# The last unit of a graph network kernel in two halves, its norm and bias on VectorE, with plain stores

## The chip, the cores and the metric

The kernel runs on one core of a Trainium2 chip. The metric is the time of one execution on the device, in microseconds, as the median of the runs shown. TensorE multiplies matrices, VectorE, ScalarE and GpSimd do elementwise work, SyncE (SP) issues DMAs. Each engine works its own instruction list in order and meets the others at semaphores.

## The reference

For each of 128 graphs of 128 nodes with 256 features, the reference computes (cut to what matters):

```python
h = relu(layernorm(x))
x = x + L0(h, adj)                  # one attention layer with top-16; this sum is "x1" in the kernel
h = relu(layernorm(x))
for l in range(3):                  # three attention layers with a feed-forward part each
    agg = softmax(mask(leaky(si + sj + b))) @ h
    h = layernorm(h + agg, g1[l], beta1[l])
    ff = gelu(h @ W1[l] + b1[l]) @ W2[l] + b2[l]
    h = layernorm(h + ff, g2[l], beta2[l])
return x + h
```

Everything is in float32. A layernorm subtracts the mean and multiplies by the inverse root of variance + 1e-5; then gamma (`g2`) and beta (`beta2`).

## The kernel before, in words

The 128 graphs are taken in 32 groups (NG) of four (G); the 128 nodes are the partitions, and a tile holds the four graphs side by side. A unit is one layer l of one group k. The 96 units are sorted by L*k + (L+1)*l (`UNITS`, line 67), so that three groups are under way at once in different layers; the last unit of all is layer 2 of group 31. `seq(k, l)` is a unit's place in this order, and most semaphores are counted by it. The order on every engine is written out by hand in three parts, `opening`, an `iteration` that is repeated 22 times, and `closing`; all that is changed lies in closing, apart from the helper `y_seq`, which without fused units in its list is the same as `seq`.

A unit's feed-forward part has eight chunks m of the 1024 hidden columns. For each chunk TensorE computes `mm1` (line 3030), ScalarE the gelu into A and a rounded copy `a_hi` (lines 1059 and 1072), VectorE (odd m, line 2329) or GpSimd (even m, line 499) the rest `a_lo`, and TensorE `mm2` (line 3047): for each of four graphs three matmuls, high by high, high by low and low by high, twelve in all (lines 3065 to 3067). They add up over the chunks in two PSUM banks: `ps_ff[0]` holds graphs 0 and 1, `ps_ff[1]` graphs 2 and 3. A gelu waits until `mm2` three chunks earlier has freed its buffer.

After the last chunk VectorE adds both banks to H, which already holds the scaled and biased input of the residual (`y_sum`, line 2338, the adds at 2346), and takes the moments of the four graphs (`moments`, lines 2105 to 2117: four bn_stats at 2111, four bn_aggr at 2116). GpSimd turns them into scale and offset (`coefs`, line 439: variance plus eps at 444, minus mean at 445, power -0.5 at 447, their product at 449). ScalarE normalises each graph (`norm`, line 1079, the activation at 1083). GpSimd multiplies by gamma and adds beta, each in two calls over two graphs (`y_scale`, lines 508 to 514, and `y_bias`, 516 to 530), and for layer 2 issues one DMA of 512 KB that adds H to the output in memory (`add_out`, line 532, the issue at 539). The output already holds x1 there: SP stored it when it was made (`store_x1`, line 313), and `add_out` waits for that. H of layer 2 is free for the next group only when this DMA has landed: `h_scale` (line 473, the multiply at 486) waits for `out_added`.

In closing, GpSimd's list around the change is: `add_out` of group 30 (line 1026); then the scale and bias of the residual and the `a_lo` of chunks 0, 2, 4, 6 of the last unit; then `y_coefs`, `y_scale`, `y_bias` and `add_out` of the last unit (line 1040). VectorE's ends with four `a_low`, `y_sum` and `y_moments` (line 3020), ScalarE's with the last `y_norm` (2076), TensorE's with `mm2` of chunks 4 to 7 (3980 to 3983).

Of the kernel before, what the change touches and what calls it, by code (L numbers as in the profile page):

```python
# [12 lines left out]
P = 128  # L13
D = 256
# [50 lines left out]


UNITS = sorted(((k, l) for k in range(NG) for l in range(L)), key=lambda u: L * u[0] + (L + 1) * u[1])

def seq(k, l):


    if isinstance(k, At):
        return k * L + ((L + 1) * l - L)
    return UNITS.index((k, l))

# [7 lines left out]
def before_last(k, l):  # L85


    return seq(k, l) - 1 if isinstance(k, At) else max(seq(k, l) - 1, 0)


def ht_at(k, l):
# [36 lines left out]
def build_program(nc, x, adj, W0, a0, attn_w, attn_b, W1, b1, W2, b2, g1, be1, g2, be2, out):  # L128
    ctx = ExitStack()
    with ctx:  # L130
# [82 lines left out]
        for name in (  # L213
            "cols_in", "rows_in", "wij_in", "w0_in", "w0_hi_made", "w0_split", "a0_in", "wa_summed", "wa_turned", "wa_made", "w1_hi_made", "bb_made", "w1_biased", "b1_made", "w1_split", "w2_hi_made", "w2_split",
            "const_made", "ident_zero", "hold_vector", "hold_sync", "hold_pool",
            "adj_in", "mask_parked", "mask_made", "adj_sum", "x1_out", "out_added",
            "xst_six", "xst_mv", "xst_ve", "xst_rstd", "xst_nmr", "x_norm",
            "e0_made", "e0_turned", "z_leaky", "z_masked", "z_maxed", "z_exped",
            "z_rden_made", "z_top1", "z_rest", "z_top2", "z_kept", "z_turned", "pt0_made", "z_mixed", "mix_hi_made", "mix_split", "z_agg",
            "z_out_made", "elu_exped", "elu_plus", "elu_minus", "x1_made",  # L220
            "rst_six", "rst_mv", "rst_ve", "rst_rstd", "rst_nmr",
            "sij_made", "sib_made", "sj_turned", "scores_leaky", "masked", "maxed", "exped", "rden_made", "p_turned", "pt_made",
            "agg_made", "y1_made",
            "hst_six", "hst_mv", "hst_ve", "hst_rstd", "hst_nmr", "h_norm", "h_turned", "ht_hi_made", "ht_split",
            "mm1_made", "gelu_made", "a_hi_made", "a_lo_gpsimd", "a_lo_vector", "mm2_made",
            "y_made", "yst_six", "yst_mv", "yst_ve", "yst_rstd", "yst_nmr", "y_norm", "y_final",
        ):
            s[name] = sem(name)
        s_yscaled = [sem(f"y_scaled{l}") for l in range(L)]
# [29 lines left out]
        def _(sp):  # L259
# [53 lines left out]
            def store_x1(k):  # L313
                if not here(k):
                    return
                sp.wait_ge(s["x1_made"], value(k * 2 + 2))
                settle(sp, s["hold_sync"], k * 2 + 2)
                sp.dma_start(out_g[value(k)], x1[:]).then_inc(s["x1_out"], 16)

            def load_mask(k, l):  # L320
                if not here(k):
# [75 lines left out]
            def closing():  # L397
                park_mask(NG - 3)
                load_adj(NG - 2)
                load_mask(NG - 4, 0)  # L400
                load_mask(NG - 5, 1)
                load_mask(NG - 6, 2)
                store_x1(NG - 4)
                load_mask(NG - 3, 0)
                park_mask(NG - 2)
                load_mask(NG - 4, 1)
                load_x(NG - 1)
                store_x1(NG - 3)
                load_adj(NG - 1)
                load_mask(NG - 5, 2)  # L410
                load_mask(NG - 2, 0)
                park_mask(NG - 1)
                load_mask(NG - 3, 1)
                store_x1(NG - 2)
                load_mask(NG - 4, 2)
                load_mask(NG - 1, 0)
                load_mask(NG - 2, 1)
                load_mask(NG - 3, 2)
                store_x1(NG - 1)
                load_mask(NG - 1, 1)  # L420
                load_mask(NG - 2, 2)
                load_mask(NG - 1, 2)

            schedule(opening, iteration, closing, sp)
            sp.wait_ge(s["out_added"], 16 * NG)
            sp.wait_ge(s["x1_out"], 16 * NG)


        @block.gpsimd
        def _(pool):  # L430
# [37 lines left out]
            def y_coefs(k, l):  # L468
                if not here(k):
                    return  # L470
                coefs("y", seq(k, l), s["y_norm"])

            def h_scale(k, l, half):
                if not here(k):
# [33 lines left out]
            def y_scale(k, l, half):  # L508
                if not here(k):
                    return  # L510
                two = slice(2 * half, 2 * half + 2)
                pool.wait_ge(s["y_norm"], value(seq(k, l) + 1))
                pool.tensor_tensor(H[:, l, two], H[:, l, two], g2_row[:, l:l + 1, :].to_broadcast([P, 2, D]),  # L513
                                   ALU.mult).then_inc(s_yscaled[l], 1)

            def y_bias(k, l, half):
                if not here(k):
                    return
                two = slice(2 * half, 2 * half + 2)
                pool.wait_ge(s_yscaled[l], value(k * 2 + half + 1))  # L520
                bias = be2_row[:, l:l + 1, :].to_broadcast([P, 2, D])
                if l == L - 1:
                    pool.tensor_tensor(H[:, l, two], H[:, l, two], bias, ALU.add).then_inc(s["y_final"], 1)
                    return
                if peeled(k, 0) and l == 0:
                    pool.wait_ge(s["w1_split"], L)
                if not peeled(k, 0):
                    pool.wait_ge(s["h_turned"], value(earlier(k, l + 1) * 2))
                    pool.wait_ge(s_scaled[l + 1], value(k * 2))
                pool.tensor_tensor(X[:, l + 1, two], H[:, l, two], bias, ALU.add).then_inc(s_x[l + 1], 1)  # L530

            def add_out(k):
                if not here(k):
# [301 lines left out]
            def closing():  # L835
# [188 lines left out]
                y_scale(NG - 2, 2, 1)  # L1024
                y_bias(NG - 2, 2, 1)
                add_out(NG - 2)
                h_scale(NG - 1, 2, 0)
                h_bias(NG - 1, 2, 0)
                a_low(NG - 1, 2, 0)
# [2 lines left out]
                a_low(NG - 1, 2, 2)  # L1032
                a_low(NG - 1, 2, 4)
                a_low(NG - 1, 2, 6)
                y_coefs(NG - 1, 2)
                y_scale(NG - 1, 2, 0)
                y_scale(NG - 1, 2, 1)
                y_bias(NG - 1, 2, 0)
                y_bias(NG - 1, 2, 1)
                add_out(NG - 1)  # L1040

            schedule(opening, iteration, closing, pool)

# [2 lines left out]
        def _(act):  # L1046
# [39 lines left out]
            def y_norm(k, l):  # L1086
                if not here(k):
                    return
                norm("y", seq(k, l), lambda g: H[:, l, g], lambda g: H[:, l, g], ACT.Identity, s["y_norm"])

            def h_norm(k, l):
                if not here(k):
# [542 lines left out]
            def closing():  # L1635
# [437 lines left out]
                a_high(NG - 1, 2, 6)  # L2073
                gelu(NG - 1, 2, 7)
                a_high(NG - 1, 2, 7)
                y_norm(NG - 1, 2)

            schedule(opening, iteration, closing, act)

# [2 lines left out]
        def _(dve):  # L2082
# [266 lines left out]
            def y_moments(k, l):  # L2349
                if not here(k):  # L2350
                    return
                n = seq(k, l)
                dve.wait_ge(s["y_made"], value(n + 1))
                moments("y", n, lambda g: H[:, l, g])

            def opening():
                x_moments(0)
# [370 lines left out]
            def closing():  # L2728
# [288 lines left out]
                a_low(NG - 1, 2, 3)  # L3017
                a_low(NG - 1, 2, 5)
                a_low(NG - 1, 2, 7)
                y_sum(NG - 1, 2)  # L3020
                y_moments(NG - 1, 2)

            schedule(opening, iteration, closing, dve)

# [2 lines left out]
        def _(pe):  # L3027
# [19 lines left out]
            def mm2(k, l, m):  # L3047
                if not here(k):
                    return
                n, at = seq(k, l), a_at(k, l, m)  # L3050
                if m == 0:
                    if peeled(k, 0):
                        pe.wait_ge(s["w2_split"], l + 1)
                    if peeled(k, 0) and l == 0:
                        pe.wait_ge(s["b1_made"], L)
                    if some(n):
                        pe.wait_ge(s["y_made"], value(n))
                if m in LOW_ON_VECTOR:
# [9 lines left out]
                last.then_inc(s["mm2_made"], 1)  # L3068

            def turn_sj(k, l):  # L3070
                if not here(k):
# [517 lines left out]
            def closing():  # L3589
# [388 lines left out]
                mm2(NG - 1, 2, 3)  # L3978
                mm1(NG - 1, 2, 7)
                mm2(NG - 1, 2, 4)  # L3980
                mm2(NG - 1, 2, 5)
                mm2(NG - 1, 2, 6)
                mm2(NG - 1, 2, 7)

            schedule(opening, iteration, closing, pe)

# [22 lines left out]
```

## Time and profile before

| | us |
|---|---|
| median of 3 runs (lowest, highest) | 2819.51 (2818.25, 2822.01) |
| profiled execution | 2820.53 |
| its span in the trace | 2818.1 |
| TensorE busy | 2712.6 |
| ScalarE, VectorE, GpSimd busy | 2328.5, 2302.2, 2082.3 |

The span runs from the first to the last recorded event; the profiled execution's own time also holds what lies around it. Times in the trace are microseconds from the span's start. Matmuls are pipelined, so the time from one to the next is shorter than the duration of one.

### The profile page before, as it was taken

What the parts mean: (1) busy time and instruction counts of PE and PEld (TensorE: products, weight loads), DVE (VectorE), ACT (ScalarE), POOL (GpSimd) and SP (SyncE); (2) the same over time, 40 slices, a digit from 0 to 9 for tenths busy, and PEclk for the clock granted to TensorE, in tenths of its full rate; (3) what the DMA queues carried; (4) which work ended last, traced back from release to release, by engine and by line L of the source; (5) the groups of instructions that cost most, each with busy time, mean ns of one, the idle gap of its engine ahead of it and who ended that gap; (6) DMA issues with size and microseconds to landing.
All of it is one profiled execution on the core that took longest, in us unless ns stands there. A gap on an engine that the chain in (4) does not pass through costs nothing.

```text
span 2818.1 us, 55394 instructions
## 1 busy us (share of the span) xinstructions
PE 2712.6 (96%) x17764; PEld 2441.1 (87%) x17764; DVE 2302.2 (82%) x7766; ACT 2328.5 (83%) x4808; POOL 2082.3 (74%) x2217
## 2 busy tenths in 40 slices
PE   5799999999999999999999999999999999999995
PEld 4688888889899999889999899999989998888884
DVE  6889878888888888888888888888888888887542
ACT  3788898888888888888888888888888888888763
POOL 1466777787777778877778777777877777877774
PEclk9899999999999999999999999999999999999997
DMA  5110110101110110110110111011111011010001
GB/s 167 47 29 22 36 31 28 35 9 35 34 35 27 35 25 19 35 35 28 35 35 9 35 35 35 27 35 22 22 35 35 28 36 33 14 22 20 11 10 15
DMA packets 96323, 88.64 MB, mean 31 GB/s; under 512 B 9120, under 2 KB 94368, under 8 KB 96032
## 3 DMA queue, kind: packets, MB, share of 16 engines
q1 hardware_dynamic: 79136, 68.32, 7.9%
q0 software_dynamic: 16896, 16.78, 4.6%
q8 instruction: 141, 2.31, 0.3%
q14 instruction: 150, 1.23, 0.1%
HBM read 47.34 MB, written 37.75 MB: 30 GB/s over the span
## 4 chain that ended last, share of the span: by engine, by line
PE 72%; POOL 9%; issue 7%; ACT 6%; DVE 4%; DMA 2%; SPq 0%; POOLq 0%; ACTq 0%; DVEq 0%
PE ps_ff L3065 10%; PE ps_mm L3042 10%; PE ps_mm L3044 9%; PE ps_ff L3066 9%; PE ps_ff L3067 9%; PE ps_mm L3043 9%; PE ps_ag L3100 5%; PE ps_ht L3112 2%; POOL a_lo L506 2%; PE ps L3164 2%; DMA out<-H 2%; POOL H L496 1%; PE ps_s L3088 1%; POOL H L513 1%; ACT X L1083 1%
## 5 line engine op out<-in xcount | busy, mean ns | idle before, releaser
L3065 PE MATMUL ps_ff<-w_hi,a_hi 128*128 128x256 f32 x3072 | 892.9, 291 | 12.6 <-POOL a_lo L506 5.9
L506 POOL TENSOR_TENSOR a_lo<-A,a_hi 128x512 fp32r<-128x512 f32 x384 | 527.3, 1373 | 482.6 <-ACT a_hi L1077 482.3
L3066 PE MATMUL ps_ff<-w_lo,a_hi 128*128 128x256 f32 x3072 | 855.2, 278 | 0.0
L3067 PE MATMUL ps_ff<-w_hi,a_lo 128*128 128x256 f32 x3072 | 854.6, 278 | 0.0
L1069 ACT ACTIVATE A<-ps_mm,b_col 128x512 f32<-128x512 f32 x768 | 517.3, 685 | 250.3 <-PE ps_ff L3067 140.7
L3042 PE MATMUL ps_mm<-ht_hi,w_hi 128*128 128x512 f32 x1536 | 625.7, 407 | 6.7 <-DVE ht_lo L2327 4.3
L3065 PEld LDWEIGHTS ps_ff<-w_hi,a_hi 128*128 128x128 f32 x3072 | 577.9, 188 | 50.6 <-issue 13.3
L3044 PE MATMUL ps_mm<-ht_lo,w_hi 128*128 128x512 f32 x1536 | 605.5, 394 | 0.0
L3043 PE MATMUL ps_mm<-ht_hi,w_lo 128*128 128x512 f32 x1536 | 603.6, 393 | 0.0
L3066 PEld LDWEIGHTS ps_ff<-w_lo,a_hi 128*128 128x128 f32 x3072 | 579.0, 188 | 12.1
L3067 PEld LDWEIGHTS ps_ff<-w_hi,a_lo 128*128 128x128 f32 x3072 | 579.0, 188 | 0.0
L2336 DVE TENSOR_TENSOR a_lo<-A,a_hi 128x512 fp32r<-128x512 f32 x384 | 385.6, 1004 | 133.5 <-ACT a_hi L1077 132.6
L1077 ACT ACTIVATE a_hi<-A 128x512 fp32r<-128x512 f32 x768 | 466.6, 629 | 4.7
L3044 PEld LDWEIGHTS ps_mm<-ht_lo,w_hi 128*128 128x128 f32 x1536 | 289.1, 188 | 62.8
L3042 PEld LDWEIGHTS ps_mm<-ht_hi,w_hi 128*128 128x128 f32 x1536 | 289.5, 189 | 57.1 <-ACT A L1069 9.8
L3043 PEld LDWEIGHTS ps_mm<-ht_hi,w_lo 128*128 128x128 f32 x1536 | 290.1, 189 | 42.6
L2268 DVE CUSTOM_DVE_ANT_0 junk<-X,wij_row 128x256 bf16<-128x256 f32 x768 | 281.0, 429 | 35.5 <-POOL X L530 29.8
L513 POOL TENSOR_TENSOR H<-H,g_row 128x512 f32<-128x512 f32 x192 | 266.6, 1401 | 54.3 <-ACT H L1083 54.3
L486 POOL TENSOR_TENSOR H<-X,g_row 128x512 f32<-128x512 f32 x192 | 267.1, 1394 | 23.7 <-DMA out<-H 15.7
L496 POOL TENSOR_TENSOR H<-H,bb_row 128x512 f32<-128x512 f32 x192 | 273.8, 1428 | 0.3
L1083 ACT ACTIVATE H<-H,st_y_nmr,st_y_rstd 128x256 f32<-128x256 f32 x384 | 199.3, 592 | 44.6 <-POOL st_y_nmr L449 44.5
L2327 DVE TENSOR_TENSOR ht_lo<-ps_ht,ht_hi 128x512 fp32r<-128x512 f32 x192 | 131.5, 685 | 102.9 <-ACT ht_hi L1149 102.9
(120 smaller groups left out, 5320.8 us busy)
## 6 DMA issues: line engine op xcount, KB each, us to landing
xr<-in_x SPq DMA_DIRECT2D x32, 512.0 KB, 4.0
out<-x SPq DMA_DIRECT2D x32, 512.0 KB, 4.8
out<-H POOLq DMA_DIRECT2D x32, 512.0 KB, 6.1
mask_in<-mask_park SPq DMA_DIRECT2D x96, 128.0 KB, 4.0
adj_sb<-in_adj SPq DMA_DIRECT2D x32, 256.0 KB, 4.4
mask_park<-mask_out SPq DMA_DIRECT2D x32, 128.0 KB, 3.9
X<-in_L_gnn_W SPq DMA_DIRECT2D x3, 1024.0 KB, 5.2
H<-in_L_gnn_W SPq DMA_DIRECT2D x3, 1024.0 KB, 8.6
```

Of the source, the lines that this page charges most:

```text
L496: pool.tensor_tensor(H[:, l, two], H[:, l, two], bb_row[:, l:l + 1, :].to_broadcast([P, 2, D]), ALU.add).then_inc(s_res[l], 1)
L506: pool.tensor_tensor(a_lo[:, at], A[:, at], a_hi[:, at].bitcast(F32), ALU.subtract).then_inc(s["a_lo_gpsimd"], 1)
L513: pool.tensor_tensor(H[:, l, two], H[:, l, two], g2_row[:, l:l + 1, :].to_broadcast([P, 2, D]), ALU.mult).then_inc(s_yscaled[l], 1)
L1069: act.activation(A[:, a_at(k, l, m)], ps_mm[m % 2][:], ACT.Gelu, bias=b1_col[:, l, m:m + 1]).then_inc(s["gelu_made"], 1)
L1077: act.activation(a_hi[:, at], A[:, at], ACT.Copy).then_inc(s["a_hi_made"], 1)
L2336: tt(a_lo[:, at], A[:, at], a_hi[:, at].bitcast(F32), ALU.subtract).then_inc(s["a_lo_vector"], 1)
L3042: pe.matmul(ps_mm[m % 2][:], w1_hi[:, l, d, cols], ht_hi[:, ht_at(k, l), d], start=(d == 0), stop=False)
L3043: pe.matmul(ps_mm[m % 2][:], w1_lo[:, l, d, cols], ht_hi[:, ht_at(k, l), d], start=False, stop=False)
L3044: last = pe.matmul(ps_mm[m % 2][:], w1_hi[:, l, d, cols], ht_lo[:, ht_at(k, l), d], start=False, stop=(d == DC - 1))
L3065: pe.matmul(out_g, a_hi[:, at, cols], w2_hi[:, l, m], start=first, stop=False, skip_group_check=True)
L3066: pe.matmul(out_g, a_hi[:, at, cols], w2_lo[:, l, m], start=False, stop=False, skip_group_check=True)
L3067: last = pe.matmul(out_g, a_lo[:, at, cols], w2_hi[:, l, m], start=False, stop=final, skip_group_check=True)
```

## The change: what it does

- TensorE: chunks 5, 6 and 7 of the last unit are split by graphs. First the six matmuls of graphs 0 and 1 for chunks 5, 6, 7, then those of graphs 2 and 3.
- VectorE: for each half in turn the sum, two bn_stats, two bn_aggr, then (H - mean) * gamma and, when GpSimd's rstd and the x1 of the half are there, H * rstd + x1, each as one instruction a graph. The second half's steps stand after the first half's.
- GpSimd: beta2 of layer 2 is added to x1 of the last group on chip, in two instructions that stand before the last unit's `h_scale`. The last unit's coefficients are only variance + eps and power -0.5, for two graphs at a time. The product with -mean, gamma, beta and the last accumulating DMA go. ScalarE's last `y_norm` goes.
- SP: x1 of the last group is no longer stored. Two plain stores of 256 KB, one a half, write H to the output at the end.

```diff
+            def last_store(k, half):
+                sp.wait_ge(s["last_final"], half + 1)
+                two = slice(2 * half, 2 * half + 2)
+                sp.dma_start(out_g[k][:, two], H[:, L - 1][:, two]).then_inc(s["last_out"], 16)
...
-                store_x1(NG - 1)
...
+                last_store(NG - 1, 0)
+                last_store(NG - 1, 1)
...
-            sp.wait_ge(s["out_added"], 16 * NG)
-            sp.wait_ge(s["x1_out"], 16 * NG)
+            sp.wait_ge(s["out_added"], 16 * (NG - 1))
+            sp.wait_ge(s["x1_out"], 16 * (NG - 1))
+            sp.wait_ge(s["last_out"], 32)
...
+            def x1_bias(k, half):
+                two = slice(2 * half, 2 * half + 2)
+                pool.wait_ge(s_x[0], ready(k, 0))
+                pool.tensor_tensor(x1[:, two], x1[:, two], be2_row[:, L - 1:L, :].to_broadcast([P, 2, D]),
+                                   ALU.add).then_inc(s["x1_biased"], 1)
+
+            def last_rstd(k, half):
+                st, two = stats["x"], slice(2 * half, 2 * half + 2)
+                pool.wait_ge(s["last_mv"], half + 1)
+                pool.tensor_tensor(st["ve"][:, two], st["mv"][:, two, 1], eps_col[:, 0:2], ALU.add).then_inc(s["last_ve"], 1)
+                pool.wait_ge(s["last_ve"], half + 1)
+                pool.tensor_tensor(st["rstd"][:, two], st["ve"][:, two], minus_half[:, 0:2], ALU.pow).then_inc(s["last_rstd"], 1)
...
                 add_out(NG - 2)
+                x1_bias(NG - 1, 0)
+                x1_bias(NG - 1, 1)
                 h_scale(NG - 1, 2, 0)
...
                 a_low(NG - 1, 2, 6)
-                y_coefs(NG - 1, 2)
-                y_scale(NG - 1, 2, 0)
-                y_scale(NG - 1, 2, 1)
-                y_bias(NG - 1, 2, 0)
-                y_bias(NG - 1, 2, 1)
-                add_out(NG - 1)
+                last_rstd(NG - 1, 0)
+                last_rstd(NG - 1, 1)
...
-                y_norm(NG - 1, 2)
...
+            def last_sum(k, half):
+                two = slice(2 * half, 2 * half + 2)
+                dve.wait_ge(s_res[L - 1], k * 2 + half + 1)
+                dve.wait_ge(s["last_mm2"], half + 1)
+                tt(flat(H[:, L - 1][:, two]), ps_ff[half][:], flat(H[:, L - 1][:, two]), ALU.add).then_inc(s["last_made"], 1)
+
+            def last_moments(k, half):
+                ...
+                for g in two:
+                    last = dve.bn_stats(st["six"][:, g], H[:, L - 1][:, g])
+                ...
+                for g in two:
+                    last = dve.bn_aggr(st["mv"][:, g], st["six"][:, g])
+                last.then_inc(s["last_mv"], 1)
+
+            def last_norm(k, half):
+                st, two = stats["x"], slice(2 * half, 2 * half + 2)
+                dve.wait_ge(s["last_mv"], half + 1)
+                for g in range(2 * half, 2 * half + 2):
+                    last = stt(out=H[:, L - 1][:, g], in0=H[:, L - 1][:, g], scalar=st["mv"][:, g, 0:1], in1=g2_row[:, L - 1],
+                               op0=ALU.subtract, op1=ALU.mult)
+                last.then_inc(s["last_scaled"], 1)
+                dve.wait_ge(s["last_rstd"], half + 1)
+                dve.wait_ge(s["last_scaled"], half + 1)
+                dve.wait_ge(s["x1_biased"], half + 1)
+                for g in range(2 * half, 2 * half + 2):
+                    last = stt(out=H[:, L - 1][:, g], in0=H[:, L - 1][:, g], scalar=st["rstd"][:, g:g + 1], in1=x1[:, g],
+                               op0=ALU.mult, op1=ALU.add)
+                last.then_inc(s["last_final"], 1)
...
-                y_sum(NG - 1, 2)
-                y_moments(NG - 1, 2)
+                last_sum(NG - 1, 0)
+                last_moments(NG - 1, 0)
+                last_norm(NG - 1, 0)
+                last_sum(NG - 1, 1)
+                last_moments(NG - 1, 1)
+                last_norm(NG - 1, 1)
...
+            def mm2_half(k, l, m, half):
+                ...        # waits for a_lo of chunk m as mm2 does
+                for g in range(2 * half, 2 * half + 2):
+                    ...    # the three matmuls of mm2 for this graph
+                if m == MC - 1:
+                    last.then_inc(s["last_mm2"], 1)
...
                 mm2(NG - 1, 2, 4)
-                mm2(NG - 1, 2, 5)
-                mm2(NG - 1, 2, 6)
-                mm2(NG - 1, 2, 7)
+                mm2_half(NG - 1, 2, 5, 0)
+                mm2_half(NG - 1, 2, 6, 0)
+                mm2_half(NG - 1, 2, 7, 0)
+                mm2_half(NG - 1, 2, 5, 1)
+                mm2_half(NG - 1, 2, 6, 1)
+                mm2_half(NG - 1, 2, 7, 1)
```

## Rows read from the trace of the kernel before

**Rows 1.** The page's first line: the span.
```profile
span 2818.1 us, 55394 instructions
```
**Rows 2.** Chain of waits, last 20 us: start us, us, what.
```profile
2799.86 0.69 DVE H L2346
...
2811.66 1.37 POOLq L130
```
**Rows 3.** Timeline after the last matmul: start us, us, engine, line, operation, tiles, count.
```profile
2798.87 0.28 PE L3067 MATMUL ps_ff<-w_hi,a_lo 128*128 128x256 f32 x1
2799.25 1.29 DVE L2346 TENSOR_TENSOR H<-ps_ff,H 128x512 f32<-128x512 f32 x2 [2.01 <-PE ps_ff L3067]
2800.58 1.41 DVE L2111 BATCH_NORM_STATS2 st_y_six<-H 128x6 f32<-128x256 f32 x4
2802.02 0.38 DVE L2116 BATCH_NORM_AGGREGATE st_y_mv<-st_y_six 128x2 f32<-128x6 f32 x4
2802.48 0.20 POOL L444 TENSOR_TENSOR st_y_ve<-st_y_mv,eps_col 128x4 f32<-128x4 f32 x1 [6.97 <-DVE st_y_mv L2116]
...
2802.91 1.03 POOL L447 TENSOR_TENSOR st_y_rstd<-st_y_ve,minus_half 128x4 f32<-128x4 f32 x1
...
2804.25 2.07 ACT L1083 ACTIVATE H<-H,st_y_nmr,st_y_rstd 128x256 f32<-128x256 f32 x4 [7.73 <-POOL st_y_nmr L449]
2806.40 2.48 POOL L513 TENSOR_TENSOR H<-H,g_row 128x512 f32<-128x512 f32 x2 [2.18 <-ACT H L1083]
...
2811.68 1.35 POOL L539 DMA_DIRECT2D out<-H  x1 [0.37 <-POOL H L523]
```
**Rows 4.** DMA issues, 2805 us to the end: count, KB, us to landing.
```profile
out<-H POOLq DMA_DIRECT2D x1, 512.0 KB, 6.0
```
**Rows 5.** Timeline of the last chunks' supply, and TensorE's first matmul of chunk 5.
```profile
2794.21 1.29 POOL L506 TENSOR_TENSOR a_lo<-A,a_hi 128x512 fp32r<-128x512 f32 x1 [4.20 <-ACT a_hi L1077]
...
2794.90 0.28 PE L3065 MATMUL ps_ff<-w_hi,a_hi 128*128 128x256 f32 x1
...
2795.16 0.69 ACT L1069 ACTIVATE A<-ps_mm,b_col 128x512 f32<-128x512 f32 x1 [1.03 <-PE ps_ff L3067]
...
2796.55 0.69 DVE L2336 TENSOR_TENSOR a_lo<-A,a_hi 128x512 fp32r<-128x512 f32 x1 [2.21 <-ACT a_hi L1077]
```
**Rows 6.** Timeline: TensorE after a VectorE result.
```profile
2773.78 0.69 DVE L2327 TENSOR_TENSOR ht_lo<-ps_ht,ht_hi 128x512 fp32r<-128x512 f32 x1 [1.90 <-ACT ht_hi L1149]
2774.52 0.80 PE L3042 MATMUL ps_mm<-ht_hi,w_hi 128*128 128x512 f32 x1 [1.41 <-DVE ht_lo L2327]
```
**Rows 7.** Timeline: GpSimd's coefficients beside two-input work of VectorE.
```profile
2690.73 0.66 DVE L2336 TENSOR_TENSOR a_lo<-A,a_hi 128x512 fp32r<-128x512 f32 x1
2690.89 0.56 POOL L444 TENSOR_TENSOR st_h_ve<-st_h_mv,eps_col 128x4 f32<-128x4 f32 x1 [0.58 <-DVE st_h_mv L2116]
...
2691.66 0.42 DVE L2268 CUSTOM_DVE_ANT_0 junk<-X,wij_row 128x256 bf16<-128x256 f32 x1
2691.87 1.08 POOL L447 TENSOR_TENSOR st_h_rstd<-st_h_ve,minus_half 128x4 f32<-128x4 f32 x1
...
2692.00 0.42 DVE L2268 CUSTOM_DVE_ANT_0 junk<-X,wij_row 128x256 bf16<-128x256 f32 x1
```
**Rows 8.** Timeline: two VectorE operations of the pair's kind, one input in PSUM.
```profile
2558.47 0.84 DVE L2311 SCALAR_TENSOR_TENSOR X<-ps_ag,a_rden,X 128x256 f32<-128x256 f32 x2
```
**Rows 9.** DMA issues around 2556 us and around 2461 us: lone plain stores from SP.
```profile
out<-x SPq DMA_DIRECT2D x1, 512.0 KB, 3.6
...
mask_park<-mask_out SPq DMA_DIRECT2D x1, 128.0 KB, 1.7
```
**Rows 10.** Timeline, GpSimd: the scale behind group 30's accumulating DMA.
```profile
2779.34 1.29 POOL L486 TENSOR_TENSOR H<-X,g_row 128x512 f32<-128x512 f32 x1 [5.19 <-DMA out<-H]
```
**Rows 11.** Busy time by stretch: stretch, length, PE, PEld, DVE, ACT, POOL busy, PEclk, DMA share, GB/s.
```profile
2774.50:2777.20 2.70, 2.68 (x6) 2.15 (x7) 0.00 (x0) 0.54 (x1) 0.00 (x0) 0.50 1.03 113
2783.80:2799.50 15.70, 15.30 (x114) 14.40 (x114) 2.33 (x4) 6.16 (x10) 6.27 (x5) 1.00 0.00 0
```

More of the change, by code:

```diff
@@ L67 @@
 UNITS = sorted(((k, l) for k in range(NG) for l in range(L)), key=lambda u: L * u[0] + (L + 1) * u[1])
+LAST = UNITS[-1]
+FUSED = []
 def seq(k, l):
@@ L88, in before_last, with y_seq @@
     return seq(k, l) - 1 if isinstance(k, At) else max(seq(k, l) - 1, 0)
+def y_seq(k, l):
+    return seq(k, l) - sum(seq(*u) < seq(k, l) for u in FUSED)
 def ht_at(k, l):
@@ L226, in build_program @@
             "y_made", "yst_six", "yst_mv", "yst_ve", "yst_rstd", "yst_nmr", "y_norm", "y_final",
+            "x1_biased", "last_mm2", "last_made", "last_six", "last_mv", "last_ve", "last_rstd", "last_scaled", "last_final", "last_out",
         ):
@@ L470, in y_coefs @@
                     return
-                coefs("y", seq(k, l), s["y_norm"])
+                coefs("y", y_seq(k, l), s["y_norm"])
             def h_scale(k, l, half):
@@ L511, in y_scale @@
                 two = slice(2 * half, 2 * half + 2)
-                pool.wait_ge(s["y_norm"], value(seq(k, l) + 1))
+                pool.wait_ge(s["y_norm"], value(y_seq(k, l) + 1))
                 pool.tensor_tensor(H[:, l, two], H[:, l, two], g2_row[:, l:l + 1, :].to_broadcast([P, 2, D]),
@@ L1088, in y_norm @@
                     return
-                norm("y", seq(k, l), lambda g: H[:, l, g], lambda g: H[:, l, g], ACT.Identity, s["y_norm"])
+                norm("y", y_seq(k, l), lambda g: H[:, l, g], lambda g: H[:, l, g], ACT.Identity, s["y_norm"])
             def h_norm(k, l):
@@ L2351, in y_moments @@
                     return
-                n = seq(k, l)
-                dve.wait_ge(s["y_made"], value(n + 1))
-                moments("y", n, lambda g: H[:, l, g])
+                dve.wait_ge(s["y_made"], value(seq(k, l) + 1))
+                moments("y", y_seq(k, l), lambda g: H[:, l, g])
+            def last_sum(k, half):
[4 more added lines that the diff above has]
+            def last_moments(k, half):
+                st, two = stats["x"], range(2 * half, 2 * half + 2)
+                dve.wait_ge(s["last_made"], half + 1)
+                dve.wait_ge(s["x_norm"], k + 1)
+                for g in two:
+                    last = dve.bn_stats(st["six"][:, g], H[:, L - 1][:, g])
+                last.then_inc(s["last_six"], 1)
+                dve.wait_ge(s["last_six"], half + 1)
+                for g in two:
[15 more added lines that the diff above has]
+                last.then_inc(s["last_final"], 1)
             def opening():
@@ L3068, in mm2 @@
                 last.then_inc(s["mm2_made"], 1)
+            def mm2_half(k, l, m, half):
+                n, at = seq(k, l), a_at(k, l, m)
+                if m in LOW_ON_VECTOR:
+                    pe.wait_ge(s["a_lo_vector"], n * len(LOW_ON_VECTOR) + LOW_ON_VECTOR.index(m) + 1)
+                else:
+                    pe.wait_ge(s["a_lo_gpsimd"], n * len(LOW_ON_GPSIMD) + LOW_ON_GPSIMD.index(m) + 1)
+                for g in range(2 * half, 2 * half + 2):
+                    out_g, cols = ps_ff[half][:, g % 2 * D:(g % 2 + 1) * D], slice(g * P, (g + 1) * P)
+                    final = m == MC - 1 and g % 2 == 1
+                    pe.matmul(out_g, a_hi[:, at, cols], w2_hi[:, l, m], start=False, stop=False, skip_group_check=True)
+                    pe.matmul(out_g, a_hi[:, at, cols], w2_lo[:, l, m], start=False, stop=False, skip_group_check=True)
+                    last = pe.matmul(out_g, a_lo[:, at, cols], w2_hi[:, l, m], start=False, stop=final, skip_group_check=True)
+                if m == MC - 1:
+                    last.then_inc(s["last_mm2"], 1)
             def turn_sj(k, l):
```

## The prediction, made blind

> **What bounds the kernel now.** I read the shares of the page first, then the chain of waits backwards from its end, then the timeline of the last 45 us engine by engine. The span is 2818.1 us [rows 1] inside an execution of 2820.53 us, so 2.43 us lie outside it; that execution was 1.02 us over the median of 2819.51. TensorE is busy 96% of the span, so almost everywhere what matters is what TensorE does; the change touches none of that, because it alters only the last of the 96 units. After the last matmul the picture is another: TensorE has nothing left, and the chain runs once through every other engine. The reader is to see one relay without overlap in [rows 2, 3]: last matmul issued 2798.87, VectorE starts 2799.25 (0.38 us later), two sums of 0.69, statistics 1.41, aggregation 0.38, GpSimd's coefficients 2802.48 to 2804.2, ScalarE's four normalisations 2804.25 to 2806.3, GpSimd's scale and bias 2806.40 to 2811.3, and the issue of the accumulating DMA at 2811.68. It lands 6.0 us later [rows 4], at 2817.68, and the span ends 0.42 us after that. The relay from 2799.25 to the end is 18.85 us, and all of it is on the path. That is the pool from which this change can take.
>
> **Start of the first half.** The twelve matmuls of one product chunk are 0.113 us apart (chunk 5 starts 2794.90, and chunks 5 to 7, 36 matmuls, end with the one issued 2798.87) [rows 3, 5]. In the new order the first halves of chunks 5, 6, 7 come first. Half of 5 runs 2794.90 to 2795.58; half of 6 needs GpSimd's a_lo, finished 2794.21 + 1.29 = 2795.50, and so starts at about 2795.6 and is through at 2796.3. Half of 7 needs VectorE's a_lo, finished 2796.55 + 0.69 = 2797.24 [rows 5]. Nothing in the change speeds that: it hangs on the gelu of 2795.16, which waits for chunk 4. TensorE follows a VectorE result by 0.05 us (2774.47 to 2774.52) [rows 6], so half of 7 starts at 2797.29, and TensorE stands idle for 1.0 us that it did not lose before. Its sixth matmul is issued 5 x 0.113 later, at 2797.86, and VectorE can start 0.38 us after, at 2798.24. So halving the chunks gains only 1.0 us at the start. TensorE then has 18 matmuls left: the last one is issued 18 x 0.113 later, 2799.89, and is usable at 2800.27.
>
> **One half on VectorE.** Sum 0.69 [rows 2]; a handover to the next VectorE instruction 0.03 (2800.55 to 2800.58) [rows 2, 3]; two statistics, of four that take 1.41 with 0.41 for one alone, 0.74; 0.03; two aggregations, of four in 0.38, 0.23 [rows 3]. That is 1.72 to the moments. Then GpSimd's inverse root and VectorE's first pair (subtract mean, multiply by gamma) run side by side, and the second pair (times rstd, plus x1) waits for both.
> - A pair on operands of 128x256 in SBUF is not in the trace. Near it lie the two-input sums of products, 0.42 long and 0.34 apart [rows 7], which give 0.76, and the pair that reads PSUM, 0.84 [rows 8]. Below, it cannot be quicker than the two statistics' 0.74 by its element count. I take 0.76, the row with both inputs in SBUF; ends 0.74 and 0.88.
> - GpSimd: 0.08 until it starts after VectorE (2802.40 to 2802.48), the sum of eps 0.20, 0.08 to the power, then the power of 128x2. That of 128x4 took 1.03, a trivial 128x4 operation 0.20 [rows 3]. Half of the part over 0.20 gives 0.62; ends 0.20 and 1.03. 0.03 back to VectorE. Undisturbed this is 1.01 us.
> - It is not undisturbed. While VectorE ran an operation with two SBUF inputs from 2690.73 to 2691.39, GpSimd's small sum took 0.56 and ended 0.06 after it, where it takes 0.20 alone; the power beside such operations took 1.08, and VectorE's kept their 0.34 spacing [rows 7]. So here the sum of eps, ready at +0.08, ends 0.06 after the first operation of the pair (+0.03 + 0.42), at +0.51; the power, due at +0.59, is partly held by the second, which ends at +0.79. Between full holding (+0.79 + 0.62) and none (+0.59 + 0.62) with its handover I take 1.37 from moments to second pair; ends 0.82 (the pair alone is the limit) and 1.78 (power at 1.03).
> The Trainium skill, SBUF — State Buffer, section "SBUF: two separate sides", says that GpSimd and a VectorE operation with two SBUF inputs take a shared port pair by an exclusive lock for the whole instruction, and the loser blocks fully. The trace agrees for the small sum (0.56 for 0.20), not for the power (1.08 and no delay of VectorE); with the rule throughout, 1.37 would be 1.50 and the sum 0.26 us more.
> One half: 1.72 + 1.37 + 0.76 = 3.85 us. The second half's products are usable at 2800.27 while VectorE is busy with the first until 2798.24 + 3.85 = 2802.09, so the second starts there with 1.8 us to spare, and VectorE is the bound: 2798.24 + 2 x 3.85 = 2805.94. Before, bias was finished at 2811.3. Taking ScalarE out, GpSimd's four passes out (2 x 2.48 us) [rows 3] and halving hides nothing of the first half behind VectorE itself: the gain is from removed passes more than from overlap.
>
> **The store.** The first half's store is issued near 2802.1, has landed long before the second and costs nothing. The second: 0.03 to SP's queue, then a plain store of 256 KB. Not in the trace; lone plain stores of the same queue took 3.6 us for 512 KB and 1.7 for 128 KB [rows 9], so on the line between them 2.33, with both as ends. The 6.0 of the accumulating DMA goes, with GpSimd's 1.35 of issue inside it. 2805.94 + 0.03 + 2.33 = 2808.30, and 0.42 of ending: 2808.72.
> The Trainium skill, DMA: Bandwidth & Descriptors, section "Anatomy of one DMA — SWDGE (gpsimd) path", states a fixed part of about 2.0 us a DMA plus bytes over 436 GB/s, which speaks against two stores for one. An estimate by it for 256 KB is 2.6 us, 0.27 more; the trace has 1.7 for 128 KB where the rule has 2.3, and the first store's fixed part is hidden here.
>
> **Added on GpSimd before the unit.** Two x1 biases of 1.24 us each (as its 128x512 passes [rows 3]) stand between the issue of group 30's accumulating DMA and the scale that waits for that DMA. GpSimd sat idle there for 5.19 us before 2779.34 [rows 10]; 2.5 us of work fit, and would at twice their length. Their input has long been read by the normalisation ahead of the first layer. Behind them wait h_scale, h_bias and the a_lo of chunk 0; none starts later. Cost 0, no gain either. If the cover were gone it would be up to 2.5 us. The x1 store taken from SP, and the waits that VectorE's `last_*` steps put ahead of others, have nobody behind them on the path: SP's later mask loads wait for VectorE's masks, and VectorE's queue ends with these steps. Bounded the same way: 0 either side. x1 is no longer read back from memory, which is inside the store's term.
>
> **Sum.** 2818.10 - 2808.72 = 9.4 us less. On its own execution 2820.53 - 9.4 = 2811.1; the median lies 1.02 lower: 2810.1 us. With the ends of the unknown terms: per half the wait 0.82 gives -0.55 and 1.78 gives +0.41, the second pair +0.12, the store -0.63 and +1.27. All low -1.7, 2808.4; all high +2.3, 2812.4. The three runs before spread from 1.3 under to 2.5 over their median; half of that either way gives about 2807 to 2814.
>
> **Rivals.**
> 1. Code or queue supply: the new steps on VectorE, GpSimd and SP stall once or twice, at 1.7 us a stall (the landing of a lone 128 KB, the nearest thing to a fetch that rows show). Against it: between dependent instructions of the old tail no gap is over 0.08 us [rows 3] but the DMA's. For it: the queues are other instructions in other places. One stall 2811.8, two 2813.5, three 2815.2. Chance 0.09, mostly within the band of no change.
> 2. TensorE's clock falls in its new idle 1.0 us at 2796.3. It is at 1.00 from 2783.8 to 2799.5, after a stall of 0.7 us at 2783; it was at 0.50 (the lower level, 1.2 GHz) at 2774.5, after 7 us of little work [rows 11]. At 0.50 the spacing doubles: half of 7 ends 0.57 later, and the second half, 18 x 0.226, is ready at 2802.9, just when VectorE is free. Price 0.6 us, 2810.7. Chance 0.06.
> 3. The halves don't overlap: VectorE waits for all of TensorE's work, so it starts at 2800.27 and not 2798.24. Price 2.0 us, 2812.1. For it, the first half is gated by the same last a_lo as the second; against it, 18 matmuls come after. Chance 0.05.
> 4. Slower than before: the GpSimd place. If the x1 biases held up the accumulating DMA or the scale behind them, everything from 2779.34 on shifts, TensorE with it, since its chunk 0 product waits for GpSimd's a_lo. The 9.4 us are used up, and it turns slower, from a start 9.4 us late on, that is when the two biases together take 5.19 + 9.4 = 14.6 us, or the DMA lands that much later; with a start 12 us late it would be 2810.1 + 12 = 2822.1. For it: the biases run while that DMA is under way, and the steps behind them are the ones TensorE waits for. Against it: a bias takes 1.24, and VectorE, whose work could stretch it, is nearly idle there. Chance 0.03.
> The remaining 0.77 is the forecast with its own range 2807 to 2814.
>
> **How the numbers follow.** 0.2% is 5.6 us, about what a measurement of this kernel can tell from no change; the line is 2813.9. The forecast lies 3.8 us below it; its own upper end, rivals 2 and 3 stay below, rival 1 crosses with two stalls, and run scatter may add a little. Faster 0.88, same 0.09, slower 0.03. Range 2806.5 to 2814.
>
> **What would show it.** VectorE's first half-sum starts at 2798.2 and about 3.85 us later the second, back to back, with no wait on TensorE; a TensorE gap of 1.0 us before the first half of chunk 7; the power 0.6 to 1.0 us long; GpSimd's two biases inside the old gap before 2779.3; the last SP store issued near 2806.0 and landed in 2.3. Wrong would be: a tail that starts at another time than 2798.2 (then the order upstream has moved), a half longer than 4.3 us, or a store over 3.6.

## The result

| | before | changed |
|---|---|---|
| median, us (lowest, highest; runs) | 2819.72 (2818.25, 2822.01; 5) | 2810.58 (2808.47, 2811.08; 5) |
| profiled execution, its span | 2820.53, 2818.1 | 2810.91, 2808.9 |

The medians differ by 9.1 us, 0.32%, which is a quotient of 0.9968; 2810.1 was forecast. The ratio of the runs, which is not worked out from the medians, is 0.9961, with a 95% interval of 0.995 to 0.9972. The same kernel ran again in a later group, with 2811.19 against 2820.5, ratio 0.9969 (0.9958 to 0.9981).

The first lines of the page answer to [rows 1]. TensorE's busy time hardly changes; the span loses 9.2 us around it.
```profile
span 2808.9 us, 55398 instructions
PE 2714.2 (97%) x17764; PEld 2441.4 (87%) x17764; DVE 2312.5 (82%) x7774; ACT 2326.4 (83%) x4804; POOL 2081.4 (74%) x2214
```
The timeline of VectorE from its last a_lo on answers to [rows 3, 5]. Columns as there.
```profile
2796.99 0.69 DVE L2362 TENSOR_TENSOR a_lo<-A,a_hi 128x512 fp32r<-128x512 f32 x1 [2.21 <-ACT a_hi L1104]
2798.79 0.69 DVE L2385 TENSOR_TENSOR H<-ps_ff,H 128x512 f32<-128x512 f32 x1 [1.11 <-PE ps_ff L3143]
2799.51 0.76 DVE L2392 BATCH_NORM_STATS2 st_x_six<-H 128x6 f32<-128x256 f32 x2
2800.30 0.25 DVE L2396 BATCH_NORM_AGGREGATE st_x_mv<-st_x_six 128x2 f32<-128x6 f32 x2
2800.59 0.91 DVE L2403 SCALAR_TENSOR_TENSOR H<-H,st_x_mv,g_row 128x256 f32<-128x256 f32 x2
2801.72 0.88 DVE L2410 SCALAR_TENSOR_TENSOR H<-H,st_x_rstd,x 128x256 f32<-128x256 f32 x2 [0.22 <-POOL st_x_rstd L559]
2802.51 0.68 DVE L2385 TENSOR_TENSOR H<-ps_ff,H 128x512 f32<-128x512 f32 x1
...
2805.41 0.88 DVE L2410 SCALAR_TENSOR_TENSOR H<-H,st_x_rstd,x 128x256 f32<-128x256 f32 x2 [0.19 <-POOL st_x_rstd L559]
```
The reader sees the first sum start 1.11 us after a_lo's end, the two pairs 0.22 us apart with GpSimd as the releaser, and the second half's sum follow the first half's last operation without a wait. GpSimd's timeline beside it, first half:
```profile
2800.63 0.20 POOL L557 TENSOR_TENSOR st_x_ve<-st_x_mv,eps_col 128x2 f32<-128x2 f32 x1 [4.69 <-DVE st_x_mv L2396]
2800.91 0.78 POOL L559 TENSOR_TENSOR st_x_rstd<-st_x_ve,minus_half 128x2 f32<-128x2 f32 x1
```
TensorE's timeline shows where it stands between the halves of chunks 6 and 7:
```profile
2796.69 0.28 PE L3143 MATMUL ps_ff<-w_hi,a_lo 128*128 128x256 f32 x1
2797.73 0.38 PE L3141 MATMUL ps_ff<-w_hi,a_hi 128*128 128x256 f32 x1 [0.76 <-DVE a_lo L2362]
...
2800.45 0.28 PE L3143 MATMUL ps_ff<-w_hi,a_lo 128*128 128x256 f32 x1
```
The DMA issues of the end, which answer to [rows 4, 9]: count, KB, us to landing.
```profile
out<-H SPq DMA_DIRECT2D x2, 256.0 KB, 2.2
```
To compare traces whose earlier parts differ by a few us, I call the time from the start of VectorE's last a_lo to the end of the span the tail. It was 2818.1 - 2796.55 = 21.55 us [rows 1, 5]; it is 2808.9 - 2796.99 = 11.91. In the repeat it is 11.97 (2808.8 - 2796.83). So 9.64 us come out of the tail, and 0.44 us are lost ahead of it (0.28 in the repeat).

### The profile page after: what moved, and what is told of

Same layout as the page of the kernel before. It is cut to its first block, busy times and chain, and to the rows that moved or that the text cites. A ratio compares the mean times of both kernels' runs of the same rounds, so it can differ in the third digit from the quotient of the medians.

```text
span 2808.9 us, 55398 instructions
## 1 busy us (share of the span) xinstructions
PE 2714.2 (97%) x17764; PEld 2441.4 (87%) x17764; DVE 2312.5 (82%) x7774; ACT 2326.4 (83%) x4804; POOL 2081.4 (74%) x2214
## 4 chain that ended last, share of the span: by engine, by line
PE 75%; POOL 7%; ACT 6%; issue 6%; DVE 4%; DMA 2%; SPq 0%; POOLq 0%; DVEq 0%; ACTq 0%
PE ps_ff L3127 10%; PE ps_mm L3104 10%; PE ps_mm L3106 10%; PE ps_mm L3105 10%; PE ps_ff L3128 10%; PE ps_ff L3129 10%; PE ps_ag L3177 5%; PE ps_ht L3189 3%; POOL a_lo L522 2%; PE ps L3241 2%; DMA out<-H 2%; PE ps_s L3165 1%; POOL H L512 1%; ACT A L1096 1%; PE ps_s L3155 1%
## 5 line engine op out<-in xcount | busy, mean ns | idle before, releaser
L1110 ACT ACTIVATE X<-X,st_h_nmr,st_h_rstd 128x256 f32<-128x256 f32 x384 | 199.3, 600 | 14.8 <-POOL st_h_nmr L465 14.8
```

The lines of the kernel that those rows point to most:

```text
L1110: last = act.activation(dst(g), src(g), func, bias=st["nmr"][:, g:g + 1], scale=st["rstd"][:, g:g + 1])
```

## The experiments

The before column of a group of runs differs a little between chips (2819.66 for the first four, 2821.76 for the next, 2820.5 for the last), so times are compared within a group, or by the ratio to before, and the tail is read from one trace of each kernel. The changed kernel's own two ratios, 0.9961 and 0.9969, lie 2 us apart; differences below that rest on the traces. Of kernels with no ratio there is one run. The last row has no tail, as its last a_lo comes in two parts.

| | median | ratio (95%) | tail |
|---|---|---|---|
| changed | 2810.58 | 0.9961 (0.995, 0.9972) | 11.91 |
| accumulating DMA | 2814.61 | 0.9982 (0.9973, 0.9991) | 16.22 |
| old norm, new stores | 2816.26 | 0.9987 (0.9978, 0.9996) | 17.62 |
| no halves | 2811.15 | 0.997 (0.9959, 0.9982) | 12.02 |
| interleaved | 2811.36 | 0.9968 (0.9956, 0.9981) | 11.36 |
| power alone | 2813.45 | | 13.91 |
| two more passes | 2812.59 | 0.997 (0.9959, 0.9981) | 11.96 |
| four more passes | 2814.72 | 0.9976 (0.9966, 0.9986) | 11.94 |
| interleaved, short stores | 2810.51 | 0.9964 (0.9952, 0.9977) | 11.00 |
| one store | 2812.37 | | 12.72 |
| chunk 7 in halves too | 2809.74 | 0.9965 (0.9951, 0.9978) | |

**One part alone: the store.** The norm, the halves and the order stay as changed; only the way out is the old one (cut to what matters).
```diff
+                store_x1(NG - 1)
-                last_store(NG - 1, 0)
-                last_store(NG - 1, 1)
+                pool.dma_start(out_g[NG - 1], H[:, L - 1], accum_op=ALU.add)   # when both halves are final
-                    ... in1=x1[:, g] ...
+                    ... in1=be2_row[:, L - 1] ...
```


> The changed kernel, but with the old way out: SP stores x1 of the last group early, VectorE's second pair adds beta alone, and one accumulating DMA of 512 KB from GpSimd ends it; halves, fused norm and everything else stay. Theory (removed passes plus a cheaper store, two terms that add up): the end of VectorE's work stays, 2806.3 from the span's start, and the way from there to the end grows from 2.6 us to 0.3 + 6.0 + 0.4 = 6.7 us, so 4.1 us slower than the changed kernel: about 2814.7 us, span 2813.0. Rival (the store is not what counts, the landing is hidden or memory takes as long either way): within 1 us of the changed kernel.

Its last DMA, GpSimd's timeline and the issue:
```profile
2804.07 1.35 POOL L1068 DMA_DIRECT2D out<-H  x1 [1.29 <-DVE H L2411]
```
```profile
out<-H POOLq DMA_DIRECT2D x1, 512.0 KB, 6.1
```
It is 4.0 us slower than the changed kernel in time (the two groups' before columns differ by 0.06) and 4.31 in the tail: the theory's 4.1, and the rival is out.

**The other part alone: norm, scale and whole chunks as before.** The two plain stores and x1 with beta stay.
```diff
-                mm2_half(...) x6; last_sum, last_moments, last_norm; last_rstd
+                mm2 of 5, 6, 7; y_sum, y_moments; y_coefs; y_norm; y_scale x2
+                pool.tensor_tensor(H[:, L - 1, two], H[:, L - 1, two], x1[:, two], ALU.add)   # twice, for y_bias
```


> The other part alone: x1 with beta on chip and two plain stores as in the changed kernel, but no halves and the old chain of norm on ScalarE, scale by gamma on GpSimd, and x1 added by GpSimd where beta was. Theory: the relay is the old one up to the last GpSimd pass, 12.1 us after VectorE starts; then 0.03 + 2.2 + 0.4: 4.1 us faster than before, 5.0 slower than the changed kernel, 2815.6 us. The two parts then add up to the whole (4.1 + 5.0 = 9.1). Rival (the halves and the overlap are needed for the store to count): within 1.5 us of before.

The old relay is back up to GpSimd's last pass, and SP's stores follow it:
```profile
2808.10 2.48 POOL L529 TENSOR_TENSOR H<-H,g_row 128x512 f32<-128x512 f32 x2 [2.19 <-ACT H L1119]
2810.54 2.48 POOL L558 TENSOR_TENSOR H<-H,x 128x512 f32<-128x512 f32 x2
```
The tail is 3.93 us shorter than before and 5.71 longer than in the changed kernel, where 4.1 and 5.0 were expected; the rival is out. The store is thus worth 4.31 us beside the new arithmetic and 3.93 beside the old, the arithmetic 5.71 beside the new stores and 21.55 - 16.22 = 5.33 beside the old one. The two parts add up to the whole's 9.64 within 0.4 us. No run parts ScalarE's share of the arithmetic from GpSimd's.

**No halves.**
```diff
-                mm2_half(...) x6
+                mm2(NG - 1, 2, 5); mm2(NG - 1, 2, 6); mm2(NG - 1, 2, 7)
-                last_sum, last_moments, last_norm for half 0, then for half 1
+                both sums, four bn_stats, four bn_aggr, four of the first pair, four of the second
```


> The changed kernel without any halving: product chunks 5 to 7 whole, all four graphs' sums, statistics and aggregations, then four of the first pair and four of the second on VectorE, GpSimd's sum and power for four graphs, stores of two graphs each. Theory (the gain is removed passes, not overlap; each half pays for its own wait on the inverse root): VectorE starts 0.9 us later after the last a_lo than in the changed kernel (2.0 instead of 1.1), takes 1.29 + 0.03 + 1.41 + 0.03 + 0.38 = 3.1 to the moments, 1.65 for four first operations that cover the power, 1.65 for four second ones: 6.5 instead of 7.5 us; end within 0.3 us of the changed kernel. Rival (halving gives the overlap that pays): 2.5 to 3 us slower than the changed kernel, as one half's 3.7 us of VectorE comes after TensorE instead of beside it.

VectorE's timeline, with GpSimd's power:
```profile
2799.38 1.29 DVE L2388 TENSOR_TENSOR H<-ps_ff,H 128x512 f32<-128x512 f32 x2 [2.01 <-PE ps_ff L3158]
...
2802.56 1.70 DVE L2418 SCALAR_TENSOR_TENSOR H<-H,st_x_mv,g_row 128x256 f32<-128x256 f32 x4
2804.36 1.67 DVE L2425 SCALAR_TENSOR_TENSOR H<-H,st_x_rstd,x 128x256 f32<-128x256 f32 x4
```
```profile
2802.88 1.08 POOL L1070 TENSOR_TENSOR st_x_rstd<-st_x_ve,minus_half 128x4 f32<-128x4 f32 x1
```
Tail 12.02 against 11.91 and 11.97: the halving, TensorE's and VectorE's together, is worth nothing that can be seen. VectorE starts 0.9 us later, and takes 6.65 us (2799.38 to 2806.03) for 7.5 (2798.79 to 2806.29). About half of the 0.85 us comes from the pairs, 3.47 us for 3.91, where four first operations nearly cover the power; the rest comes from sums and statistics that run four in a row, 3.18 us for 3.59. The rival, a gain by overlap of 2.5 to 3 us, is out.

**VectorE's order interleaved.**
```diff
                 last_norm(NG - 1, 0)      # the first pair only
                 last_sum(NG - 1, 1)
                 last_moments(NG - 1, 1)
+                last_add(NG - 1, 0)       # the second pair, once rstd is there
+                last_norm(NG - 1, 1)
+                last_add(NG - 1, 1)
```


> The changed kernel with VectorE's order changed: sum, statistics, first pair of half 0; sum and statistics of half 1; second pair of half 0; first pair and second pair of half 1. The wait for the inverse root of half 0 is then filled. Theory: VectorE's idle 0.22 us in half 0 goes, that of half 1 (0.19) stays; VectorE's work ends 0.2 to 0.3 us sooner, no difference in time that runs can tell. Rival (the halves lose much by waiting on each other): over 1 us faster.

The tail is 0.55 us shorter, twice what was expected and less than the rival's 1: the halves' sums and statistics now run with no wait, and in the second half GpSimd's power runs beside the first half's second pair. Runs can't tell it. In its second half the small sum is held up, 0.34 us for 0.20, as it is in the two versions below that keep this order:
```profile
2804.32 0.34 POOL L557 TENSOR_TENSOR st_x_ve<-st_x_mv,eps_col 128x2 f32<-128x2 f32 x1 [1.56 <-DVE st_x_mv L2396]
2804.74 0.82 POOL L559 TENSOR_TENSOR st_x_rstd<-st_x_ve,minus_half 128x2 f32<-128x2 f32 x1
```

**The power by itself.**
```diff
                 dve.wait_ge(s["last_mv"], half + 1)
+                dve.wait_ge(s["last_rstd"], half + 1)
                 for g in ...: stt(... ALU.subtract, ALU.mult)
```


> The changed kernel, but VectorE's first pair also waits for the inverse root, so nothing of VectorE runs beside GpSimd's sum and power. If the power of 128x2 is 0.62 by itself and the measured 0.75 to 0.78 is contention, it falls to about 0.62; if contention plays no part, it stays at 0.75 to 0.78. Either way each half gets longer: no overlap of the pair with GpSimd, 1.1 + 0.9 + 0.9 after the moments, about 0.8 us more a half, 1.6 us in all.

```profile
2801.63 0.72 POOL L559 TENSOR_TENSOR st_x_rstd<-st_x_ve,minus_half 128x2 f32<-128x2 f32 x1
```
The power takes 0.72 and 0.69 us in the two halves with VectorE still, 0.78 and 0.75 beside it: that of 128x2 costs about 0.7 by itself, not the 0.62 of the forecast, and the contention is 0.06. The tail grows by 2.0 us, where 1.6 was expected.

**GpSimd's gap filled.**
```diff
                 x1_bias(NG - 1, 0)
                 x1_bias(NG - 1, 1)
+                gap_pass(0); gap_pass(1)          # 128x512 adds into a tile that nobody reads; four in the second run
```


> Two more passes of 128x512 on GpSimd behind the two x1 biases (results go to a tile that nobody reads). The gap before the scale was 2.23 us in the changed kernel, two passes take 2.5: the scale starts up to 0.3 us later after the accumulating DMA's issue. Theory (the biases are covered, and the DMA runs by itself): DMA issue to scale 6.1 becomes at most 6.5, time within 0.5 us of the changed kernel. Rival (GpSimd's work holds up its own DMA): the DMA lands later by some of the 2.5 us and all behind it too.

> Four more passes, 5.0 us, with 2.23 us of cover: the scale starts 2.8 us later after the DMA's issue, the a_lo of chunk 0 with it. Theory (this is the place that sets TensorE's chunk 0 product): nearly all of the 2.8 us arrives at the end, some of it is absorbed by first-layer products that TensorE has left; 2 to 2.8 us slower than the changed kernel, 2812.6 to 2813.4. Rival (GpSimd's order here has slack): under 1 us.

GpSimd in the changed kernel, which answers to [rows 10], then TensorE's first product of chunk 0 in the kernel with two and in the one with four more passes:
```profile
2773.03 1.34 POOL L568 DMA_DIRECT2D out<-H  x1 [0.44 <-POOL H L539]
2773.89 3.02 POOL L551 TENSOR_TENSOR x<-x,be_row 128x512 f32<-128x512 f32 x2
2779.14 1.28 POOL L502 TENSOR_TENSOR H<-X,g_row 128x512 f32<-128x512 f32 x1 [2.23 <-DMA out<-H]
```
```profile
2785.59 0.36 PE L3135 MATMUL ps_ff<-w_hi,a_hi 128*128 128x256 f32 x1 [0.65 <-POOL a_lo L522]
```
```profile
2788.75 0.36 PE L3137 MATMUL ps_ff<-w_hi,a_hi 128*128 128x256 f32 x1 [2.74 <-POOL a_lo L522]
```
From the DMA's issue to the scale there are 6.53 us before, 6.11 in the changed kernel, 6.26 with two more passes and 8.31 with four. The DMA itself lands 6.4 us after its issue before and 6.0, 6.1 and 6.2 in the other three. So the biases hold up neither the DMA nor the scale. Past the cover GpSimd's order does set TensorE's: with four passes 25.86 us lie between that issue and the last a_lo, for 23.96 and 24.04 in the two traces of the changed kernel, and the median is 2.1 us above that of the kernel with two, at the low end of the theory's 2 to 2.8. That is the place that rival 4 named; beyond the biases it needs more than the 2.2 us of cover that they leave to cost anything.

**One store of 512 KB.**
```diff
-                last_store(NG - 1, 0)
-                last_store(NG - 1, 1)
+                sp.dma_start(out_g[NG - 1], H[:, L - 1])        # when both halves are final
```


> The changed kernel with one plain store of 512 KB at the very end for the two of 256 KB. Theory (the first store is hidden, the last one's size sets its landing): 3.6 us as the lone 512 KB store of x1 before, for 2.2: tail 13.3 us from the start of the last a_lo instead of 11.9. Rival (a fixed part rules the landing): under 0.6 us more.

```profile
out<-H SPq DMA_DIRECT2D x1, 512.0 KB, 2.9
```
Neither expectation holds: the store lands in 2.9 us, and the tail grows by 0.8. Why the 512 KB of [rows 9] took 3.6 stays open. Of the 4.31 us that the accumulating DMA costs, 0.8 is thus the split into two stores and 3.5 the kind of DMA; whether the adding or GpSimd's queue makes it, no run tells.

**Versions that should beat both.** The interleaved order, with the second half stored as two stores of one graph:
```diff
+                for g in range(2, G):
+                    sp.wait_ge(s["last_final"], g + 1)
+                    sp.dma_start(out_g[k][:, g:g + 1], H[:, L - 1][:, g:g + 1])
```


> A version that should beat both: VectorE interleaved as in the run before it, and the second half stored as two stores of one graph (128 KB), each when its graph is done. Theory: tail from the last a_lo 11.4 us as with the interleaved order, less 0.4 us that a lone store of 128 KB lands sooner than one of 256 KB (1.7 to 1.9 against 2.2): 11.0 us against 11.9 in the changed kernel. In time 0.9 us, at the edge of what runs tell: 2809.7. Rival (a third store costs its own fixed part, since two are under way together): the last store lands in 2.2 or more, tail 11.4 or longer.

```profile
out<-H SPq DMA_DIRECT2D x1, 256.0 KB, 2.2
out<-H SPq DMA_DIRECT2D x2, 128.0 KB, 1.8
```
The tail is 11.00, as expected; the time, 2810.51, is not told apart from the changed kernel's. On top of that, chunk 7's gelu, copy and a_lo in halves, with the control beside it:
```diff
-                gelu(NG - 1, 2, 7); a_high(NG - 1, 2, 7); a_low(NG - 1, 2, 7)
+                gelu_high_half(NG - 1, 2, 7, 0); gelu_high_half(NG - 1, 2, 7, 1)
+                a_low_half(NG - 1, 2, 7, 0); a_low_half(NG - 1, 2, 7, 1)      # mm2_half waits for its own half
```


> VectorE interleaved, the second half stored graph by graph, and chunk 7's gelu, rounded copy and a_lo also done in two halves, so that TensorE's first half of chunk 7 needs only the first half of each. Theory (with VectorE bound, what is left to gain is its start): the chain gelu, copy, a_lo takes 1.24 instead of 2.08 us for the first half, TensorE's idle time before it shrinks from about 1.0 to 0.2 us, VectorE's first sum starts 2.35 us after the last gelu's start instead of 3.19; from that start to the end 11.6 us against 13.3 in the changed kernel and 12.4 in the version before: 1.7 us faster than the control. Rival (smaller instructions on ScalarE and VectorE cost their fixed part twice, and TensorE's second half becomes late): within 0.5 us of the interleaved version, under 1.2 us faster than the control.

> The changed kernel unaltered, as the control of this group: 9 us faster than before on the same chip (ratio 0.9961 to 0.997), tail from the start of the last a_lo 11.9 us.

```profile
2796.18 0.48 ACT L1114 ACTIVATE A<-ps_mm,b_col 128x256 f32<-128x256 f32 x1 [1.03 <-PE ps_ff L3153]
```
```profile
2797.14 0.43 DVE L2381 TENSOR_TENSOR a_lo<-A,a_hi 128x256 fp32r<-128x256 f32 x1 [1.78 <-ACT a_hi L1117]
2797.95 0.43 DVE L2381 TENSOR_TENSOR a_lo<-A,a_hi 128x256 fp32r<-128x256 f32 x1 [0.39 <-ACT a_hi L1117]
2798.70 0.69 DVE L2404 TENSOR_TENSOR H<-ps_ff,H 128x512 f32<-128x512 f32 x1 [0.32 <-PE ps_ff L3167]
```
From the last gelu's start to the end there are 2807.9 - 2796.18 = 11.72 us, and 2808.8 - 2795.45 = 13.35 in the control: 1.63 us shorter, where 1.7 was expected. VectorE's first sum comes 2.52 us after the gelu's start for 3.21, so about 0.7 us is chunk 7's part and the rest that of the order and the short stores. In time it is 1.45 us under the control, the lowest median of all, but the intervals of the ratios overlap; the gain is shown by the trace alone.

## Why the prediction was right

It was right in result and mechanism, and its terms hold within some tenths of a us. That the sum comes out as close as it does, 2808.72 for a span of 2808.9, is in part luck: the tail is 0.26 us shorter than forecast, and 0.44 us were lost ahead of it. These are its steps against the measured ones.

- **The pool.** The whole of the gain lies in the relay after the last matmul, as [rows 2, 3] had it. Predicted tail 2808.72 - 2796.55 = 12.17, measured 11.91 and 11.97.
- **Start of the first half.** 1.00 us from a_lo's end to VectorE's first sum predicted, 1.11 measured; TensorE's first matmul after its idle time takes 0.22 to the next and not 0.113. Its idle time before its half of chunk 7 is there, 0.76 us by the trace and 1.0 from issue to issue.
- **One half.** 3.85 predicted, 3.72 measured (2798.79 to 2802.51). The term most off is the wait from the moments to the second pair, 1.37 predicted, 1.17 and 1.14 measured. Two errors cancel in part: the power takes 0.7 by itself and not 0.62, and GpSimd's small sum, which I let VectorE's first operation hold up to 0.51 as in [rows 7], ran its 0.20 undisturbed. There GpSimd came 0.16 us after VectorE had started, here 0.04 us; in the interleaved order it came 0.16 us after a pair had started, and it took 0.34. That the start's lead decides is argued from these rows, not isolated. The moments took 1.76 for 1.72. The second pair, forecast at 0.76, is 0.79 to the next instruction (2801.72 to 2802.51), and 0.88 where nothing follows it; the last pair's end is what the store waits for.
- **The rule on the shared port.** Applied throughout, the exclusive lock of the Trainium skill (SBUF — State Buffer, "SBUF: two separate sides") would have made the wait 1.50, by the forecast's estimate. The trace disagrees at this place: the wait was 1.17 and 1.14, the small sum took 0.20, the power 0.06 more than by itself, and VectorE's pair 0.91 for 0.88. The interleaved order's 0.34 for the small sum is the one row at this end that leans the rule's way.
- **The second half follows without a wait on TensorE**, as forecast: its last matmul is issued at 2800.45, VectorE takes it at 2802.51. That removed passes count and overlap little was said in the forecast; the run without halves shows that in this order it counts for nothing.
- **The store.** 2.33 predicted for 256 KB, 2.2 measured; from VectorE's end (2806.29) to the end 2.61 for 2.78. The value is nearly right by a line through an upper point that doesn't hold here: 1.8, 2.2 and 2.9 us for 128, 256 and 512 KB at this end. The Trainium skill (DMA: Bandwidth & Descriptors, "Anatomy of one DMA — SWDGE (gpsimd) path") gave an estimate of 2.6 by its fixed 2.0; it states that fit for DMAs that GpSimd issues, and these stores come from SP. Here the fixed part, an estimate from the runs, is about 1.5 (2.2 less the 0.7 that 256 KB more cost), and the run with one store shows two stores to be better, as the first is hidden.
- **The biases on GpSimd** cost nothing, shown by the trace and by the run with two more.
- **Rivals.** No stall of code or queue is in the tail's rows. The clock did not fall in TensorE's idle time: the granted clock is 1.00 from 2796.3 to 2800.2 (the row stands under the next point). The halves do overlap: VectorE starts at 2798.79, TensorE's last matmul is issued at 2800.45. The slower case needs far more work in GpSimd's gap than the change puts there.
- **Ahead of the tail 0.44 us were lost**, for which the forecast had no term. 0.22 of it is there at group 30's DMA already (2773.03 for 2772.81); in the repeat (2772.79) it is not, and 0.28 us are lost in all. The rest goes with the clock after TensorE's wait for the last unit's first products. Busy time by stretch of before, then of the changed kernel, PEclk third from the end:
```profile
2779.00:2783.00 4.00, 4.00 (x18) 3.02 (x17) 0.94 (x1) 2.93 (x5) 3.58 (x3) 1.00 0.00 0
```
```profile
2779.00:2783.00 4.00, 4.00 (x16) 3.16 (x16) 0.00 (x0) 2.42 (x5) 3.78 (x4) 0.82 0.00 0
...
2796.30:2800.20 3.90, 3.14 (x27) 2.94 (x26) 2.07 (x4) 0.63 (x1) 0.00 (x0) 1.00 0.00 0
```
Before, matmuls of 0.39 begin 3.1 us after that restart (2774.52), in the changed kernel 5.7. No instruction there is changed on TensorE, and the run without halves, with the same GpSimd order, has them after 3.5. So the late return is not shown to be an effect of the change; what makes it late stays open.

## What to carry to other kernels

At the end of this kernel every pass over the data was on the path. Taking passes and handovers between engines out and ending with plain stores that are split so that the last one is small gave all of the 9.6 us. Splitting the work into halves gave nothing in the order chosen, because the engine that finishes both was the bound and each half paid its own wait for a small serial result. Where a split is wanted, put the second part's independent work into the first part's wait, and look one step upstream at what releases the first part: the first gave 0.55 us in the trace here, the second about 0.7.

## What was not expected of the hardware

- After a restart at the lower level, the return to the full clock came after very different times in kernels with the same instructions there: matmuls of 0.39 to 0.40 us began 3.0 us (two more passes) to 6.1 us (accumulating DMA) after the first matmul of the last unit, 5.7 and 5.5 in two traces of the very same kernel. Where TensorE waits for nothing up to chunk 0's product, that product starts 8.5 us after the first matmul with a return after 3.5 us (no halves) and 9.8 us after it with one after 6.1: it moves a single run by up to about 1.3 us.
- A power on GpSimd takes 1.03 us for 128x4 and 0.7 for 128x2. By a line through the two, an estimate, a little under 0.4 us of it is fixed.
- Plain stores of 128, 256 and 512 KB landed 1.8, 2.2 and 2.9 us after issue (the 128 KB ones 0.4 us apart and close behind a third store, the others alone); the accumulating one of 512 KB from GpSimd took 6.1.
